# Local attention on TensorE: even and odd heads in one stage, alternating between the array's halves, with new turn tables

## The diff under test

The four chunks of scores and of values on TensorE become two stages of two chunks each. `scores(j)` writes the mask into both score banks, then goes through the head pairs and writes each product for the even head (array rows 0 to 63) and, right behind it, for the odd head (rows 64 to 127). `values(j)` does the same for the two halves of the output partitions. So `scores(1)` waits for the exponentials of both chunks of tile 0, and `values(j)` for both copies of transposed probabilities. The number, shape and type of the matmuls stay as they were.

```diff
-            def scores(c):
+            def scores(j):
                 def stage(i, p):
-                    j, odd = c // 2, c % 2
                     after(pe, s_trc, i, CH, 2 * j + 2)
-                    if c >= 2:
-                        after(pe, s_exp, i, CH, c - 1)
+                    if j:
+                        after(pe, s_exp, i, CH, 2)
                     else:
-                        after(pe, s_exp, i - 1, CH, c + 3)
+                        after(pe, s_exp, i - 1, CH)
...
-                    bank = sbank[c % 2]
-                    rows = slice(odd * HALF, (odd + 1) * HALF)
-                    nc.tensor.matmul(bank[:, :], g.ident_b[:, :], mask[:, j:j + 1, :].to_broadcast([P, PAIRS, P]),
-                                     start=True, stop=False)
+                    for odd in range(2):
+                        nc.tensor.matmul(sbank[odd][:, :], g.ident_b[:, :], mask[:, j:j + 1, :].to_broadcast([P, PAIRS, P]),
+                                         start=True, stop=False)
                     for k in range(PAIRS):
...
+                        for to, q, first, n in ((slice(at, at + WIN1), 2 * j, 2 * j, 1), (slice(at + WIN1, at + P), 2 * j, 2 * j - 1, 1),
+                                                (slice(at, at + P), 2 * j + 1, 2 * j, 2)):
+                            if first < 0:
+                                continue
+                            out = slice((q % 2) * WIN1, (q % 2 + 1) * WIN1)
+                            for odd in range(2):
+                                rows = slice(odd * HALF, (odd + 1) * HALF)
+                                last = nc.tensor.matmul(sbank[odd][out, to], qkT[rows, p, 0, k, q * WIN1:(q + 1) * WIN1],
+                                                        qkT[rows, p, 1, k, first * WIN1:(first + n) * WIN1], start=False,
+                                                        stop=last_pair and (n == 2 or first == 2 * j - 1 or not j))
+                                if last_pair and n == 2:
+                                    last.then_inc(s_S, 1)
...
-            def values(c):
+            def values(j):
                 def stage(i, p):
-                    j, odd = c // 2, c % 2
-                    after(pe, s_ptc, i, CH, c + 1)
-                    if c == 0:
+                    after(pe, s_ptc, i, CH, 2 * j + 2)
+                    if j == 0:
...
                     for k in range(PAIRS):
-                        cols = slice((2 * k + odd) * DH1, (2 * k + odd + 1) * DH1)
                         for half, vals in enumerate((ve, v)):
                             at = k * P + half * WIN1
-                            last = nc.tensor.matmul(obank[odd * DH1:(odd + 1) * DH1, at:at + WIN1], vals[:, p, j, cols],
-                                                    pT[:, c % 2, k, half * WIN1:(half + 1) * WIN1], start=True, stop=True)
-                    last.then_inc(s_pv, 1)
+                            for odd in range(2):
+                                cols = slice((2 * k + odd) * DH1, (2 * k + odd + 1) * DH1)
+                                last = nc.tensor.matmul(obank[odd * DH1:(odd + 1) * DH1, at:at + WIN1], vals[:, p, j, cols],
+                                                        pT[:, odd, k, half * WIN1:(half + 1) * WIN1], start=True, stop=True)
+                    last.then_inc(s_pv, 2)
```

The turn tables of every engine in all three parts are replaced as well. Two rows of each kind, from TensorE's table of the first part and of the local part:

```diff
-            (modulations, 0, (72,)),
-            (out_t, 0, (82, 111, 161, 200,)),
+            (modulations, 0, (7,)),
+            (out_t, 0, (82, 118, 166, 199,)),
...
-                (scores(0), 0, (22, 34, 58, 70, 140, 155, 183, 196,)),
-                (scores(1), 0, (23, 38, 61, 75, 142, 159, 185, 197,)),
-                (values(0), 0, (37, 56, 79, 93, 158, 175, 200, 213,)),
-                (values(1), 0, (41, 57, 83, 95, 165, 177, 204, 216,)),
+                (scores(0), 0, (16, 33, 49, 66, 120, 138, 153, 170,)),
+                (scores(1), 0, (26, 40, 56, 78, 127, 146, 163, 179,)),
+                (values(0), 0, (38, 52, 71, 81, 140, 158, 173, 187,)),
+                (values(1), 0, (43, 61, 76, 87, 151, 165, 180, 191,)),
```

More of the change, by code:

```diff
@@ L302, in sync @@
         return (
[L303 to L309, removed]
+            (load(0), 0, (2,)),
+            (load(1), 0, (4,)),
+            (load(2), 0, (0,)),
+            (load(3), 0, (5,)),
+            (load(4), 0, (3,)),
+            (load(5), 0, (6,)),
+            (load(6), 0, (1,)),
             (load(7), 0, (7,)),
[L311 to L314, removed]
+            (load(8), 0, (14,)),
+            (ones_rows, 0, (10,)),
+            (stack, 0, (15, 16, 20, 27,)),
+            (load(9), 0, (9,)),
             (load(10), 0, (12,)),
[L316 to L322, removed]
+            (row(0), 0, (18, 22, 26, 31,)),
+            (row(1), 0, (17, 23, 29, 32,)),
+            (load(11), 0, (8,)),
+            (row(2), 0, (19, 24, 28, 33,)),
+            (load(12), 0, (11,)),
+            (row(3), 0, (21, 25, 30, 34,)),
+            (load_late, 0, (13,)),
         )
@@ L527, in tensor @@
[L527 to L546, removed]
@@ L547, in tensor @@
-            (modulations, 0, (72,)),
-            (out_t, 0, (82, 111, 161, 200,)),
-            (proj_o, 0, (86, 116, 164, 202,)),
-            (y_t, 0, (89, 123, 168, 205,)),
+            (xT, 0, (1, 5, 10, 28,)),
+            (proj_q, 0, (2, 6, 12, 31,)),
+            (out_bias, 0, (22,)),
+            (proj_k, 0, (3, 8, 19, 51,)),
+            (proj_v, 0, (4, 9, 20, 63,)),
+            (scores(0), 0, (11, 33, 67, 124,)),
+            (scores(1), 0, (13, 39, 70, 127,)),
+            (scores(2), 0, (14, 43, 71, 129,)),
@@ new lines, in tensor @@
+            (scores(3), 0, (15, 46, 78, 131,)),
+            (scores(4), 0, (16, 47, 89, 133,)),
+            (neg_t(0), 0, (26, 61, 88, 145,)),
+            (scores(5), 0, (17, 48, 92, 140,)),
+            (neg_t(1), 0, (27, 66, 108, 151,)),
+            (scores(6), 0, (18, 49, 95, 142,)),
+            (scores(7), 0, (23, 55, 96, 146,)),
+            (scores_t(0), 0, (34, 69, 100, 153,)),
+            (scores(8), 0, (24, 56, 103, 149,)),
+            (scores_t(1), 0, (35, 72, 102, 154,)),
+            (scores(9), 0, (25, 57, 111, 152,)),
@@ new lines, in tensor @@
+            (scores_t(2), 0, (36, 73, 104, 158,)),
+            (scores_t(3), 0, (37, 75, 125, 159,)),
+            (neg_t(2), 0, (29, 81, 116, 160,)),
+            (scores(10), 0, (30, 58, 114, 157,)),
+            (scores_t(4), 0, (38, 76, 128, 163,)),
+            (scores(11), 0, (32, 59, 119, 162,)),
+            (scores_t(5), 0, (40, 79, 130, 164,)),
+            (values(0), 0, (42, 80, 117, 165,)),
+            (scores_t(6), 0, (41, 90, 132, 169,)),
+            (back(0), 0, (45, 83, 121, 171,)),
@@ new lines, in tensor @@
+            (values(1), 0, (44, 84, 135, 177,)),
+            (neg_t(3), 0, (53, 85, 126, 174,)),
+            (scores_t(7), 0, (50, 91, 134, 170,)),
+            (back(1), 0, (54, 86, 139, 185,)),
+            (scores_t(8), 0, (52, 93, 137, 179,)),
+            (values(2), 0, (60, 101, 144, 189,)),
+            (scores_t(9), 0, (64, 94, 138, 182,)),
+            (scores_t(10), 0, (65, 97, 141, 183,)),
+            (back(2), 0, (62, 106, 147, 195,)),
+            (scores_t(11), 0, (68, 99, 143, 187,)),
@@ L551, in tensor @@
+            (values(3), 0, (74, 109, 150, 194,)),
+            (back(3), 0, (77, 112, 156, 197,)),
+            (modulations, 0, (7,)),
+            (out_t, 0, (82, 118, 166, 199,)),
+            (proj_o, 0, (87, 122, 172, 202,)),
+            (y_t, 0, (98, 123, 175, 205,)),
         )
@@ L705, in vector @@
[L705 to L710, removed]
+            (silu_c, 0, (2,)),
+            (first_modulations, 0, (4,)),
+            (measure, 0, (1, 7, 9, 10,)),
+            (normalise, 0, (3, 8, 11, 15,)),
+            (out_bias, 0, (25,)),
+            (rotate(0), 0, (5, 12, 22, 33,)),
@@ new lines, in vector @@
+            (rotate(1), 0, (6, 13, 23, 48,)),
+            (masks, 0, (14,)),
+            (maxima(0), 0, (16, 32, 51, 77,)),
+            (maxima(1), 0, (17, 34, 52, 78,)),
+            (maxima(2), 0, (19, 36, 54, 79,)),
+            (maxima(3), 0, (20, 37, 58, 81,)),
+            (maxima(4), 0, (21, 38, 59, 83,)),
+            (maxima(5), 0, (24, 39, 60, 87,)),
+            (maxima(6), 0, (26, 40, 61, 88,)),
+            (maxima(7), 0, (27, 43, 62, 89,)),
+            (maxima(8), 0, (28, 44, 66, 92,)),
@@ new lines, in vector @@
+            (maxima(9), 0, (29, 46, 72, 95,)),
+            (maxima(10), 0, (30, 47, 75, 96,)),
+            (maxima(11), 0, (31, 49, 76, 99,)),
+            (divide(0), 0, (41, 56, 74, 101,)),
+            (divide(1), 0, (42, 57, 86, 116,)),
+            (divide(2), 0, (50, 67, 90, 117,)),
+            (divide(3), 0, (55, 73, 94, 119,)),
+            (modulations, 0, (18,)),
+            (gated_bias, 0, (35,)),
+            (add, 0, (63, 80, 104, 123,)),
+            (stats, 0, (64, 84, 105, 124,)),
@@ L753, in gpsimd @@
         return (
```

(139 more changed lines are left out.)

304 lines of the change are left out of this document (89 added, 215 removed).

## The program it belongs to

```python
def local_attention(q, k, v):
    b, h, n, d = q.shape                       # h = 8 heads, d = 64
    w = n // WINDOW                            # windows of 64 tokens
    bq = q.reshape(b, h, w, WINDOW, d) * QK_SCALE
    bk = k.reshape(b, h, w, WINDOW, d)
    bv = v.reshape(b, h, w, WINDOW, d)
...
    bk, bv = (look_around(bk), look_around(bv))   # the window before and the own one
...
    sim = jnp.einsum('bhwid,bhwjd->bhwij', bq, bk)
    mask = (i < j) | (i > j + WINDOW) | (j == -1)
    sim = jnp.where(mask, -jnp.finfo(sim.dtype).max, sim)
    attn = jax.nn.softmax(sim, axis=-1)
    out = jnp.einsum('bhwij,bhwjd->bhwid', attn, bv)
```

## The kernel as it stood

| | before |
|---|---|
| time, median of 2 runs | 526.79 us (526.58 to 527.0) |
| the profiled execution: its time, and its slowest core's span | 527.37 us, 525.6 us |
| spans of the 8 cores | 511.3 to 525.6 us |
| TensorE matmul busy, whole span | 449.9 us (86%) |
| VectorE, ScalarE, GpSimd busy | 270.4, 264.0, 188.5 us |
| share of full TensorE clock, mean of the slowest core | 0.878 |

### Profiler output for the unedited kernel

One profiled execution on the slowest core, in us unless ns is written; L12 is line 12 of the kernel. 1 busy time (PEld: TensorE's weight loads), 2 busy tenths in 40 slices (PEclk: granted clock), 3 DMA queues, 4 the chain that ended last, 5 costly groups with the idle time before them and its releaser, 6 DMA issues. The chain is left out here.

```text
span 525.6 us, 8496 instructions; the slowest of 8 cores (511.3 to 525.6 us)
## 1 busy us (share of the span) xinstructions
PE 449.9 (86%) x2978; PEld 324.3 (62%) x2978; DVE 270.4 (51%) x678; ACT 264.0 (50%) x627; POOL 188.5 (36%) x252
## 2 busy tenths in 40 slices
PE   2529799999999999987653778999999789999995
PEld 2315455765665666765432546778798667777894
DVE  3415232233432342356634899874327979844254
ACT  3102223223333335487833648788754548867662
POOL 0211332133221315234320486644315656723230
PEclk9999999999755565779955698999999979999999
DMA  5154242025000006100000530001101200011001
GB/s 121 21 59 51 32 68 23 1 69 58 4 0 2 0 2 196 35 0 2 0 0 0 173 96 2 1 1 34 31 1 60 72 20 33 2 32 31 1 2 40
DMA packets 15102, 18.10 MB, mean 34 GB/s; under 512 B 3226, under 2 KB 10708, under 8 KB 15060
## 3 DMA queue, kind: packets, MB, share of 16 engines
q1 hardware_dynamic: 15060, 17.56, 15.3%
HBM read 7.46 MB, written 0.52 MB: 15 GB/s over the span
## 5 line engine op out<-in xcount | busy, mean ns | idle before, releaser
L654 DVE TENSOR_REDUCE a_negm<-bank 128x2 fp32r<-128x512 f32 (+1 forms) x48 | 33.1, 690 | 70.5 <-PE bank L408 42.9
L2250 ACT ACTIVATE l_probs<-bank,l_negm,l_rn 128x128 f32<-128x128 f32 x128 | 56.8, 460 | 9.2 <-DVE l_negm L2042 9.0
L736 POOL TENSOR_SCALAR_AFFINE_SELECT a_probs<-a_probs 128x256 f32<-128x256 f32 (+1 forms) x48 | 23.2, 486 | 101.3 <-ACT a_probs L812 101.3
L2167 POOL TENSOR_TENSOR l_probs<-l_probs,l_rec 128x512 f32<-128x512 f32 x32 | 33.7, 1061 | 46.3 <-DVE l_rec L2050 46.3
L812 ACT ACTIVATE a_probs<-bank 128x512 f32<-128x512 f32 x48 | 27.9, 596 | 44.0 <-PE bank L447 43.7
L2151 POOL TENSOR_TENSOR l_qk<-l_ra,l_rb 128x512 f32<-128x512 f32 x32 | 40.7, 1279 | 13.3 <-DVE l_rb L2008 12.8
L447 PE MATMUL bank<-a_qk_stack 25*128 25x256 f32 (+1 forms) x128 | 36.5, 424 | 2.8 <-DMA a_qk_stack<-a_negT 2.7
L1799 PE MATMUL bank<-l_qkT 64*64 64x128 f32 x256 | 37.8, 290 | 0.0
L447 PEld LDWEIGHTS bank<-a_qk_stack 25*128 25x128 f32 x128 | 29.0, 306 | 9.3 <-issue 5.8
L1834 PE MATMUL bank<-l_pT,l_ve 128*64 128x64 f32 x256 | 32.6, 228 | 1.1 <-ACT l_oT L2273 1.1
L1724 PE MATMUL bank<-l_wsplit,l_hsplit 128*128 128x512 f32 x96 | 31.9, 450 | 1.8 <-DVE l_rb L2008 1.0
(11 more groups left out here) (271 smaller groups left out, 1113.7 us busy)
## 6 DMA issues: line engine op xcount, KB each, us to landing
a_qk_stack<-a_qk_halves SPq DMA_DIRECT2D x8, 256.0 KB
l_hv<-l_hsplit SPq DMA_DIRECT2D x8, 256.0 KB, 2.4
l_ve<-l_v SPq DMA_DIRECT2D x8, 256.0 KB, 3.2
l_wqkv<-in_wqkv SPq DMA_DIRECT2D x2, 768.0 KB, 4.6
a_qk_stack<-a_qk_halves SPq DMA_DIRECT2D x8, 128.0 KB
l_hs<-l_h SPq DMA_DIRECT2D x8, 128.0 KB, 2.3
l_ve<-l_v SPq DMA_DIRECT2D x8, 128.0 KB, 3.0
l_w<-in_w SPq DMA_DIRECT2D x2, 341.0 KB, 5.0
```

Of the source, the lines that this page charges most:

```text
L654: nc.vector.tensor_reduce(negm[:, p, h:h + n, 0 if k == 0 else 1], sbank[at % 2][:, :].rearrange("p (h k) -> p h k", h=n), axis=AX_X, op=A ...
L736: last = nc.gpsimd.affine_select(heads[:, :, 0, :], heads[:, :, 0, :], [[0, n], [1, P]], ALU.is_ge, 0.0, base=0, channel_multiplier=-1)
L2167: nc.gpsimd.tensor_tensor(probs[:, c, :, :], probs[:, c, :, :], rec[:, p, c, :].unsqueeze(2).to_broadcast([P, PAIRS, P]), ALU.mult).then_i ...
L2250: last = nc.scalar.activation(probs[:, c, k, :], sbank[c % 2][:, k * P:(k + 1) * P], ACT.Exp, bias=negm[:, p, c, k:k + 1], scale=rn[:, p, ...
```

## On the chip

The kernel now needs 7.7% less time.

| | before | after |
|---|---|---|
| time, median | 527.74 us | 487.85 us (11 runs, 485.18 to 491.5) |
| ratio after / before | | 0.9235, 95% interval 0.9189 to 0.9281 |
| the profiled execution: its time, its slowest core's span | 527.37, 525.6 us | 489.44, 487.7 us |
| first transpose of the local part, by core | 271.4 to 287.4 us | 255.1 to 263.9 us |
| the local part from there to the end, slowest core | 238.2 us | 223.8 us |

In some executions the cores of one die run longer at a lower granted clock; ratios leave these out, and the kernel with the mask written twice has no ratio, as only one of its six executions (544.15 us) was free of this.

The account below looks back on a forecast made before the run. TensorE was taken to set the local part's end, busy 202.35 of 221 us. Values 15 us and scores 8 us gave 23 at most, less 8 given back, new turns zero: 512 us, between 499 and 527.

Parts of the forecast that it names:

- the new turns of the first two parts: New order of stages ahead of the local part: counted as zero, give or take 5 us.
- The mechanism of the local part: Local part, TensorE: different parts of the array run at once, so a tile's values take 1.1 us instead of 2.14.
- The local part as a whole: Local part: 23 us at most from values and scores, 8 us given back; 15 us were forecast.
- Values: Values in the local part: 31 us on the chain, half of it gained, 15 us.
- Scores: Scores in the local part: 26 us on the chain, 30% gained, 8 us, limited by issuing 48 passes in a row.
- The way back: Local part: 8 us given back for longer waits in the chain and a TensorE nearer to the other engines.
- the faster TensorE is nearer to the other engines: Local part: a faster TensorE comes nearer to the other engines' 143 us; one of two causes for 8 us given back.
- that scores wait for the exponentials of both chunks: Local part: second tile's scores wait for both exponentials of the first, exposing more chain; other cause for 8 us given back.
- The forecast's other side: Halves do not overlap for values, exponentials exposed 0.5 us at each of 16 tiles, turns cost some: about 535 us; slower by over 2% 0.08.

## Afterwards

### Why the prediction was wrong, and where it was right

**The step that failed** is the term that counted the new turns of the first two parts as zero, give or take 5 us. Alone they take the kernel from 527.41 to 504.25 us, 23 us, more than the whole change of the local part does (15.0 us). The forecast gave no reason for the zero: an order of stages was taken as neutral as long as no operation changes. That is the main cause of the measured 487.85 us; the other is the alternation in the local part.

**What the turns change.** Over the eight cores of the profiles, the first local transpose comes at 279.7 us in the mean before, and at 258.8 us with only the first parts' new turns. TensorE's idle time ahead of it falls from 56.3 to 41.8 us in the mean, 14.5 us: 6.3 us in the attention and 8.2 us behind it. The other 6.4 us are busy time of the same matmuls. In the attention the busy time falls from 180.9 to 170.4 us; part of it comes back in the tail. The kernel's time is that of its slowest core, and there the busy time weighs more: on the core that reaches the local part last, the attention is 20.1 us shorter, 17.3 us of it busy time, and the stretch behind it 2.7 us.

**Why the same matmuls take less.** In the attention nearly every matmul of 128x256 takes either about 634 ns or 379 to 405 ns. In the local part a matmul of 128x512 takes 628 ns in stretches whose granted clock is 0.50 and 397 ns where it is 0.98 to 1.00, nearly the same ratio, so the long duration is read as the lower level. Before, on core 0, all of them from 180 us to the end of the attention are at the long one; with the new turns, on core 6 (the latest of that profile), all are at the short one:

```profile
L464 PE MATMUL bank<-a_probs,a_v_aug x32: 632/634/636, 188.1 to 211.6; 128*32 128x256 f32 x32
```

```profile
L464 PE MATMUL bank<-a_probs,a_v_aug x24: 379/391/403, 185.5 to 195.4; 128*32 128x256 f32 x24
```

So it is on all eight cores: from 180 us on, the medians of the eight cores are 632 to 634 ns before and 391 ns with the new turns. That the durations go with the end of the attention, at the same program and the same amount of work, is shown by the cores of one execution. Short ones are those under 500 ns, out of a core's 128:

| kernel | short ones: end of the attention, us |
|---|---|
| before | 0: 222.1; 16: 220.5, 220.6; 24: 206.8 to 212.3 (five cores) |
| new turns in the first two parts | 24: 199.8, 199.8; 28: 202.0; 32: 200.8; 44: 197.0; 48: 192.4 to 195.3 (three cores) |
| new order only for the first 60 us | 0: 216.5; 16: 208.7; 24: 201.5, 214.6; 36: 195.7, 196.0; 43: 196.6; 48: 196.8 |
| before, mask matmul issued twice | 16: 230.7 to 234.0 (four cores); 32: 222.6; 56: 204.3, 208.1; 80: 195.4 |

Two things are read from it. The slowest core before has no short ones, and with the new turns no core has fewer than 24. And at the same 24 short ones the attention ends at 199.8 us with the new turns and at 206.8 to 212.3 us before, so the new order also gains 7 to 12.5 us without more of them; this counts one form of matmul and not the others. How the new order gets the array to the short durations at the end of the attention on every core stays open: doubling a full-height matmul there did not do it on most cores. The cores differ in their data as well, but a core's own data does not fix its time: in three executions of the kernel before, the span of core 6 was 499.7, 524.4 and 526.0 us. How many of the 23 us are due to the durations and how many to less waiting could not be split further than this.

**By stretch.** With the new order only for about the first 60 us the time did not move (527.25 us). With it up to the end of the attention it was 509.55 us, and throughout 504.25 us: 16 to 18 us in the attention behind its start, 5 to 7 us in the tail of the experts.

**Where it was right.** The mechanism of the local part was right. TensorE was expected to run matmuls in different halves of its array at once when they follow each other, and it is this that gives the time: with the new stages and turns, but the even heads first and then the odd ones, the kernel took 502.1 us, 14.25 us more than with the alternation. The local part as a whole was forecast at 15 us, and the local change alone took the kernel from 527.41 to 512.43 us, 15.0 us.

**The terms under these 15 us were off, and that they sum up is partly luck.** The forecast took 15 us for the values, 8 us for the scores and gave 8 us back.

- Values: TensorE's busy time on them fell by 17.8 us (36.21 to 18.43), near the 15. A tile's values went from 2.14 to 1.08 to 1.17 us. About 0.3 us of this is not the alternation: 32 passes in one stage took 1.83 to 1.90 us without it.
- Scores: they were taken at 30%, because 48 passes in a row would limit them. That did not hold: 48 passes took 1.20 us where 24 had taken 1.07, and the busy time on scores fell by 19.7 us (38.15 to 18.41), 52%. The forecast had put the start of a pass 10 ns behind the one ahead of it, in one pair; over the 24 passes of that stage the mean is 40 ns, against 58 ns for values, and after the change it is 25 ns over 48 passes.
- The way back: of the 37.5 us, 28.5 arrived in TensorE's busy time in the local part and 14.5 in its length. Of the 9 us that did not arrive, 6.6 are the projections to queries, keys and values, more of which ran at 628 instead of 397 ns: the granted clock is 0.50 for the first 26 us of the new local part, 10.6 us before. The other 14 us are more idle time of TensorE.

Of the two causes named for what is given back, one is seen: the faster TensorE is nearer to the other engines. It waits 8.3 instead of 1.0 us for VectorE's rotation of queries and keys, and 6.6 us for GpSimd's division. The other, that scores wait for the exponentials of both chunks, is not what TensorE waits for in the kernel after (1.2 us, before 2.3), though the exponentials went from 2% to 4% of the chain that ends last. It may be what shows in the old order of stages: there the same two functions made the kernel slower by 17.5 us (544.94 us), the maxima waited 43.2 us for the scores, and TensorE waited 7.3 us for the exponentials before a mask. The forecast's other side was 535 us and partly for such a case, so it was no remote one; the new local turns kept it away.

### What to carry to other kernels

A new order of the stages is a change of its own and needs its own term in a forecast: in this kernel it gave 23 us where nothing else changed, and it decided whether the same matmuls made the kernel 15 us faster or 17.5 us slower. Where matmuls fill only half of the array's rows or columns, let neighbours in the program use different halves; it took a stage of values from 1.83 to 1.90 us down to 1.08 to 1.17 us. When cores with the same program end far apart, compare the duration of one form of matmul between them before anything else: here the number of 128x256 matmuls at about 391 instead of 634 ns told which cores would be early, and the time follows the slowest.

### What the runs showed of the hardware that was not expected

The granted clock of a stretch, as the profile gives it, does not always fit the durations. With only the first parts' new turns, two cores in the same stretch of the attention; first core 2, then core 3, by stretch (the clock is the third number from the end) and by matmul:

```profile
120.00:140.00 20.00, 19.77 (x98) 13.12 (x97) 6.73 (x21) 8.13 (x16) 7.62 (x17) 1.00 0.35 40
...
L464 PE MATMUL bank<-a_probs,a_v_aug x16: 631/633/635, 126.2 to 134.4; 128*32 128x256 f32 x16
```

```profile
120.00:140.00 20.00, 19.77 (x93) 13.00 (x93) 7.41 (x24) 7.16 (x15) 6.52 (x14) 0.50 0.32 36
...
L464 PE MATMUL bank<-a_probs,a_v_aug x16: 631/633/635, 124.4 to 132.6; 128*32 128x256 f32 x16
```

The record says the higher level, 2.4 GHz, for one and the lower, 1.2 GHz, for the other; their matmuls take 633 ns alike, and the two end the attention at 195.3 and 193.5 us, the "slower" one first. From 160 us on both take 391 ns, and both rows say 1.00. Between 100 and 160 us core 2's rows say 1.00 throughout and core 3's 0.50 to 0.54, with 631 to 637 ns in both. So in the attention the durations go with the time, and the clock of a row may not.

The Trainium skill says in "TensorE: Matmul & The Clock Gate", section Seeing it yourself, that the clock gate's trace events were seen to be unreliable on trn2 and want a cross-check. This case agrees: 1.00 and 0.50 beside the same 633 ns.

The spread was a second surprise. Before the change the spans of the cores lie 14 to 31 us apart in most executions, and core 6, with the same program, took 499.7 us in one and 526.0 us in another.
